# ScalarE's order in every second step of an attention pipeline: gates ahead of half of the exponents, one exponent ahead of the keys, eleven at the end

## The chip, the cores and the metric

One Trainium2 chip, one of its cores. The metric is device time in microseconds (us): the median of several executions of the kernel. A profile is a trace of one execution; it has its own time, which is a little longer than the median.

## What is computed

A batch of 8 sequences of 512 tokens with 128 features goes through a causal attention with a layer norm, then through a network of six layers, then through another layer norm. Each layer is an attention over windows of 32 tokens (each query sees its own window and the one ahead of it) with 16 heads of 64, and a feed-forward part with an exact GELU gate:

```python
def attn_layer(x, Wqkv, qs, ksc, Wo):
    qkv = x @ Wqkv
    q, k, v = jnp.split(qkv, 3, -1)              # then 16 heads of 64
    q = l2norm(q) * qs
    k = l2norm(k) * ksc
    q = q * cos * scale + rotate_half(q) * sin * scale
    k = k * cos * inv + rotate_half(k) * sin * inv
    out = local_attention(q, k, v)               # softmax over 64 slots of two windows
    return out @ Wo

def ffn_layer(x, g, bln, W1, b1, W2, b2):
    xn = (x - mu) / jnp.sqrt(var + 1e-05) * g + bln
    hg = xn @ W1 + b1
    a, gate = jnp.split(hg, 2, -1)
    return a * jax.nn.gelu(gate, approximate=False) @ W2 + b2

for i in range(DEPTH):                           # DEPTH = 6
    x = attn_layer(shift_tokens(x), Wqkv[i], q_scale[i], k_scale[i], Wo[i]) + x
    x = ffn_layer(shift_tokens(x), ln_g[i], ln_b[i], W1[i], b1[i], W2[i], b2[i]) + x
```

## The kernel before

The tokens' features stay in the core's own memory through all six layers, and the weights are loaded layer by layer. A sequence is four tiles of 128 tokens, so the six layers are 192 tiles in a row, and one **step** of a software pipeline takes in one tile and works on five: the newest tile is projected and rotated (stage 0), the one before it is transposed into keys and queries (stage 1), the next is scored and exponentiated (stage 2), the next applies its probabilities to the values (stage 3), the oldest goes through the output projection (stage 4). The feed-forward part of a pair of tiles is spread over two steps as well: its mean and its down projection lie in even steps, its up projection, its gate and its variance in odd steps. So time repeats in **pairs** of an even and an odd step.

Each engine has its program written out by hand, in a fixed order. The engines meet at semaphores only, and an engine that waits holds back all that stands behind the wait in its own program. The names that matter here:

- `exponents` (ScalarE): the softmax's exponentials of stage 2. A tile has 16 heads, in two halves of eight (`par` 0 and 1); one activation of 128x64 per head reads the scores `ps` and writes the probabilities `pr`. A half waits for its row maxima (`max_done`). `exp_done` is raised at the end of a half, and everyone who waits for it waits for both halves.
- `gate` (ScalarE): the three GELU activations `gl` of odd steps, each behind its part of TensorE's up projection (`mm1_done`). `hidden` (VectorE) multiplies them into `hh`.
- `turned` (ScalarE): evacuates TensorE's transposes from the PSUM pair `pt`, first the keys `kT`, later the queries `qT`.
- `square` (ScalarE): squares of the projections, `sq`; VectorE's `rotate` of the same chunk waits for it.
- `turn` (TensorE): transposes the rotated tile `rt` into `pt`. The up projection writes the same `pt`, so in odd steps the transposes of the keys wait until VectorE's `hidden` has read the two parts of it that lie in `pt`:

```python
up_read = None if even or not fed[1] else f * FC - 1
...
elif up_read is not None:
    pe.wait_ge(h_done, up_read)
```

- `score` (TensorE): opens each step with stage 2's scores. It waits for `qT` of the step before (`qk_evac`).

ScalarE holds the function table of one of Exp and Gelu at a time; the compiled program has an `ACT_TABLE_LOAD` wherever an activation needs the other table. Copy and Square run under both.

Of the kernel before, what the change touches and what calls it, by code (L numbers as in the profile page):

```python
# [38 lines left out]
PAIRS = HEADS // 2  # L39
# [12 lines left out]
def build(nc, x, qw, kw, vw, wqkv, wo, w1, w2, lp, qks, rope, ident, masks, out):  # L52
    ctx = ExitStack()
    with ctx:
# [3 lines left out]
        def sem(name):  # L58
            return ctx.enter_context(nc.semaphore(name))
# [140 lines left out]
        max_done = sem("max_done")  # L200
        exp_done = sem("exp_done")
# [50 lines left out]
        def halves_of(two):  # L252
            return two[:, :, :].rearrange("p a (i t) -> p i a t", t=HALF)
# [6 lines left out]
        def apart(eng):  # L260

            eng.sem_inc(passed, 1)
# [4 lines left out]
        def live(part, j):  # L267

            if part == "first":
                return [j >= d for d in range(5)]  # L270
            if part == "loop":
                return [True] * 5
            return [j < d for d in range(5)]
# [5 lines left out]
        def sequence(g, back):  # L279

            return ((g + (B - back)) & (B - 1)) * SKEW
# [57 lines left out]
        def copied(pair):  # L339

            return (pair + 1) * COPIES
# [584 lines left out]
        def _(act):  # L926
# [4 lines left out]
            def round_weights(l, c):  # L931

                at = slice(c * INNER, (c + 1) * INNER)
                act.wait_ge(w_load[c % 2], l * 16 + 16 if c == 1 else l * 32 + (32 if c == 2 else 16))
                apart(act)
                act.activation(w_hi[:, at], w_in[:, c % 2, :], ACT.Copy).then_inc(w_high, 1)

            def round_up(l):

                act.wait_ge(w1_load, l * 16 + 16)  # L940
                apart(act)
                act.activation(w1_hi[:, :], w1_s[:, :], ACT.Copy).then_inc(w1_high, 1)
# [38 lines left out]
            def stage(slot, at):  # L981

                act.activation(x_hi[:, slot * P:(slot + 1) * P], xs_all[:, bass.ds(at, P)], ACT.Copy).then_inc(xt_ready, 1)

            def square(j, t, part, cs):
                for c in cs:
                    if c % 2 == 0 and (part != "first" or j > 0):
                        act.wait_ge(ss_ready, t * 2 + c // 2 - 1)
                    act.wait_ge(u_done, t * QC + c + 1)
                    act.activation(sq[:, c, :], pu[:, c % 2, :], ACT.Square).then_inc(sq_done, 1)  # L990

            def values(j):
                act.activation(v[:, j % 2, :, :], pu[:, :, :], ACT.Copy).then_inc(v_evac, 1)

            def exponents(j, t, par):

                act.wait_ge(max_done, t * 2 + par + 1)
                for c in range(PAIRS):
                    e = act.activation(pr[:, j % 2, c, par, :], ps[:, par, c * SLOTS:(c + 1) * SLOTS], ACT.Exp,  # L999
                                       bias=mx[:, j % 2, par, c:c + 1], accum_out=rs[:, j % 2, c, par:par + 1])  # L1000
                e.then_inc(exp_done, 1)

            def turned(j, t, cs):

                g = cs[0] // 2
                act.wait_ge(tr_done, t * 2 + g + 1)
                dst = qT[:, j % 2, :, :] if g else kT[:, :, j % 2 * P:(j % 2 + 1) * P]
                act.activation(dst.rearrange("p i (a t) -> p i a t", t=HALF), halves_of(pt), ACT.Copy).then_inc(qk_evac, 1)  # L1008

            def gate(f, c):  # L1010

                m = FROWS[c]
                act.wait_ge(mm1_done, f * FC + c + 1)
                apart(act)
                to = (pt[0:m, 0, :], pt[0:m, 1, :], px[0:m, 1, :])[c]
                act.activation(gl[0:m, c, :], to[:, PART:2 * PART], ACT.Gelu, bias=b1_s[0:m, FC + c:FC + c + 1])\  # L1016
                    .then_inc(gelu_done, 1)

            def round_normed(f):

                act.wait_ge(xn_done, f + 1)
                apart(act)
                act.activation(xn_hi[:, :], xn[:, :], ACT.Copy).then_inc(xn_high, 1)

            def attention_step(part, j, g, fed, role):
                t = g * NT + j
                has = live(part, j)
                at = [(j - d) % NT for d in range(5)]
                even = j % 2 == 0
                f = g * 2 + j // 2 - 4  # L1030
                if has[0] or j == 0:
                    if j % 2 == 0:
                        act.wait_ge(x_ready, g * 4 + j + 2)
                    stage(j % 2, sequence(g, 0) + j * P)
                if has[4]:
                    if j == 0:
                        act.wait_ge(wo_load, ((g - 1) >> 3) * 16 + 16)
                    act.wait_ge(ot_done, t - 3)
                    act.activation(oT[:, at[4] % 2, :, :].rearrange("p i (a t) -> p i a t", t=HALF), halves_of(pt), ACT.Copy)\  # L1039
                        .then_inc(ot_evac, 1)  # L1040
                if has[3]:
                    act.wait_ge(pt_done, t - 2)
                    act.activation(pT[:, :, :].rearrange("p i (a t) -> p i a t", t=HALF), halves_of(px), ACT.Copy)\
                        .then_inc(pt_evac, 1)
                if has[0]:
                    square(j, t, part, (0, 1))
                if role == "last" and j == 3:
                    round_weights((g >> 3) + 1, 0)
                early = part == "first" and j == 1
                if has[2]:  # L1050
                    exponents(at[2], t - 2, 0)
                if not even and fed[1]:
                    for c in range(FC):
                        gate(f, c)
                if early:
                    square(j, t, part, (2, 3))
                if has[1]:
                    turned(at[1], t - 1, (0, 1))
                if has[0] and not early:
                    square(j, t, part, (2, 3))  # L1060
                if role == "last" and j == 3:
                    round_weights((g >> 3) + 1, 1)
                if role == "second" and j == 3:
                    round_up(g >> 3)
                if even and fed[1]:
                    round_normed(f)
                if has[2]:
                    exponents(at[2], t - 2, 1)
                if has[1]:
                    turned(at[1], t - 1, (2, 3))  # L1070
                if has[1]:
                    if part != "first" or j > 1:
                        act.wait_ge(vs_done[j % 2], copied(g * 2 + (j - 2) // 2))
                    act.wait_ge(vu_done, t * 2)
                    values(at[1])
                if role == "first" and j == 0:
                    round_weights(g >> 3, 2)

            def finish(g, h, fed):

                if fed[1]:
                    round_normed(g * 2 + h - 4)
                    for c in range(FC):
                        gate(g * 2 + h - 4, c)

            pipeline(act, attention_step, finish, True)

            act.wait_ge(x_ready, B * 4 + DEPTH * PARTS * 2)
            with act.Fori(0, B // 2) as i:
                for par in range(2):  # L1090
                    at = i * (2 * SKEW) + par * SKEW
# [356 lines left out]
```

## Time and profile before

| | |
|---|---|
| median of 3 runs | 3518.69 us (3516.15 to 3523.04) |
| the profiled execution | 3525.99 us, its span 3524.2 us |
| busy in the span | PE 87%, DVE 80%, ACT 79%, POOL 64% |
| chain that ended last | PE 52%, ACT 37%, issue 8%, DVE 2%, POOL 1% |
| one pair of steps in the steady part | 34.05 us |

PE is TensorE's matmuls, DVE is VectorE, ACT is ScalarE and POOL is GpSimd. No engine is busy all the time; in the chain (the work that set the end, followed back from the last instruction) TensorE and ScalarE take turns. In the rows further down, times are in us from the start of the span; a row of the timeline gives the start, the duration, the engine, the line, the operation, out<-in, and in brackets how long the engine had been idle and who released it. ACT's rows overlap slightly with the ones behind them.

### The profile page before, as it was taken

How to read it: one execution, taken by the hardware profiler on the slowest of the kernel's cores; microseconds unless marked ns; L12 is line 12 of the kernel's file. 1: busy time of each engine (PE TensorE's matmuls, PEld its weight loads, DVE VectorE, ACT ScalarE, POOL GpSimd, SP SyncE). 2: the span in 40 equal slices, each digit the busy share in tenths (PEclk: the TensorE clock that was granted, in tenths of full speed). 3: DMA queues.
4: the chain of work that ended last, by engine and by line, in shares of the span. 5: the costliest groups of instructions: out<-in, count | busy, mean ns of one | idle time of the engine just before them, and what ended most of it. 6: DMA issues, size and time to landing. Idle time of an engine off the chain costs nothing.

```text
span 3524.2 us, 179889 instructions
## 1 busy us (share of the span) xinstructions
PE 3052.8 (87%) x71952; PEld 2488.7 (71%) x71952; DVE 2813.7 (80%) x5988; ACT 2787.9 (79%) x8799; POOL 2256.1 (64%) x2481
## 2 busy tenths in 40 slices
PE   6798888889888888988888888988888888988884
PEld 4577777777777777777777777777777777777763
DVE  4688888888888788888888888878888888888864
ACT  4488888888888888888888888888888888888882
POOL 2376666766666766666766666676666676666651
PEclk9899999999999999999999999999999999999996
DMA  2021111112111112111112111122111111211110
GB/s 84 16 60 48 45 45 45 52 52 71 45 45 45 51 52 65 52 45 45 51 51 65 45 46 47 50 56 61 50 45 45 46 52 52 67 47 45 45 46 24
DMA packets 112922, 175.90 MB, mean 50 GB/s; under 512 B 27280, under 2 KB 33680, under 8 KB 112784
## 3 DMA queue, kind: packets, MB, share of 16 engines
q1 hardware_dynamic: 112784, 174.41, 18.4%
q8 instruction: 44, 0.72, 0.1%
q14 instruction: 94, 0.77, 0.1%
HBM read 21.22 MB, written 2.10 MB: 7 GB/s over the span
## 4 chain that ended last, share of the span: by engine, by line
PE 52%; ACT 37%; issue 8%; DVE 2%; POOL 1%; DMA 0%; DVEq 0%; ACTq 0%; SPq 0%; POOLq 0%
ACT pr L999 18%; PE ps L686 9%; PE pu L697 7%; PE pt L722 7%; PE pu L699 5%; PE pu L698 5%; ACT qT L1008 5%; PE px L782 5%; PE px L805 3%; ACT L999 3%; PE ps L679 3%; ACT L1016 3%; ACT sq L990 3%; PE px L722 3%; ACT gl L1016 2%
## 5 line engine op out<-in xcount | busy, mean ns | idle before, releaser
L999 ACT ACTIVATE pr<-ps,mx 128x64 f32<-128x64 f32 x3072 | 915.6, 331 | 1.4
L581 POOL TENSOR_TENSOR rt<-rt,rn 128x512 f32<-128x512 f32 x768 | 777.4, 1043 | 200.4 <-DVE rn L1197 193.4
L999 ACT ACTIVATION_READ_ACCUMULATOR pr<-ps,mx 128x1 f32 x3072 | 688.1, 224 | 0.0
L571 POOL TENSOR_TENSOR rt<-rt,tmp 128x512 f32<-128x512 f32 x384 | 502.5, 1330 | 154.7 <-DVE tmp L1167 154.7
L1166 DVE TENSOR_TENSOR rt<-pu,tab 128x512 f32<-128x512 f32 x768 | 526.4, 685 | 69.9 <-ACT sq L990 60.8
L990 ACT ACTIVATE sq<-pu 128x512 f32<-128x512 f32 x768 | 458.4, 598 | 118.6 <-PE pu L699 86.6
L697 PE MATMUL pu<-w_hi,x_lo 128*128 128x512 f32 x1152 | 523.9, 455 | 10.7 <-POOL x_lo L508 6.1
L1167 DVE TENSOR_TENSOR tmp<-pu,tab 128x512 f32<-128x512 f32 x768 | 523.1, 681 | 0.0
L558 POOL TENSOR_TENSOR rt<-rt,tmp 128x512 f32<-128x512 f32 x384 | 479.5, 1270 | 48.0 <-DVE tmp L1167 47.6
L1174 DVE TENSOR_REDUCE ss<-sq 128x16 f32<-128x1024 f32 x384 | 465.5, 1212 | 3.0
L698 PE MATMUL pu<-w_lo,x_hi 128*128 128x512 f32 x1152 | 461.3, 400 | 0.0
L699 PE MATMUL pu<-w_hi,x_hi 128*128 128x512 f32 x1152 | 461.2, 400 | 0.0
L722 PE MATMUL pt<-idn,rt 64*128 64x64 f32 x6144 | 277.9, 230 | 156.3 <-DVE hh L1232 154.1
L1008 ACT ACTIVATE kT<-pt 128x1024 f32<-128x1024 f32 x192 | 197.7, 1029 | 246.7 <-PE pt L722 246.5
L782 PE MATMUL px<-oT,wo_s 128*128 128x128 f32 x3072 | 382.7, 278 | 0.0
L1203 DVE TENSOR_REDUCE mx<-ps 128x8 f32<-128x512 f32 x384 | 247.4, 686 | 169.1 <-PE ps L686 163.5
L722 PEld LDWEIGHTS pt<-idn,rt 64*128 64x128 f32 x6144 | 230.4, 141 | 205.8 <-issue 174.2
L782 PEld LDWEIGHTS px<-oT,wo_s 128*128 128x128 f32 x3072 | 366.8, 192 | 5.4
L1039 ACT ACTIVATE oT<-pt 128x1024 f32<-128x1024 f32 x192 | 196.9, 1026 | 217.9 <-PE pt L722 217.5
L686 PEld LDWEIGHTS ps<-kT,qT 64*32 64x32 f32 x24576 | 277.9, 106 | 100.8 <-issue 87.6
L686 PE MATMUL ps<-kT,qT 64*32 64x64 f32 x24576 | 341.3, 225 | 3.4 <-issue 3.4
L762 PE MATMUL px<-v,pT 64*32 64x64 f32 x6144 | 326.4, 226 | 0.0
(150 smaller groups left out, 7127.9 us busy)
## 6 DMA issues: line engine op xcount, KB each, us to landing
vw<-v SPq DMA_DIRECT2D x768, 64.0 KB, 2.0
vw<-v SPq DMA_DIRECT2D x384, 128.0 KB, 2.3
vwx<-v SPq DMA_DIRECT2D x384, 128.0 KB, 2.4
w_in<-wqkv SPq DMA_DIRECT2D x20, 512.0 KB, 3.8
wo_s<-wo SPq DMA_DIRECT2D x6, 512.0 KB, 3.5
w_s<-w SPq DMA_DIRECT2D x7, 341.0 KB, 4.5
out<-x SPq DMA_DIRECT2D x8, 256.0 KB, 2.3
w_b<-w SPq DMA_DIRECT2D x6, 192.5 KB, 2.3
```

What stands on the lines that cost most here:

```text
L571: pool.tensor_tensor(rt[:, j % 2, c, :], rt[:, j % 2, c, :], tmp[:, c, :], ALU.add).then_inc(rope_done, 1)
L581: pool.tensor_tensor(r, r, per_head(rn[:, j % 2, c, :]), ALU.mult).then_inc(norm_done, 1)
L686: mm = nc.tensor.matmul(ps[w * i:w * i + w, par, c * SLOTS:(c + 1) * SLOTS], qT[row:row + DH, j % 2, c, w * i:w * i + w], keys(row, c, j % ...
L697: nc.tensor.matmul(pu[:, g, :], lo, w_h, start=True, stop=False)
L698: nc.tensor.matmul(pu[:, g, :], hi, w_l, start=False, stop=False)
L699: nc.tensor.matmul(pu[:, g, :], hi, w_h, start=False, stop=True).then_inc(done, 1)
L722: mm = nc.tensor.transpose(pair[:, g, i * HALF:(i + 1) * HALF], tile_of(i, rows), idn[rows, rows])
L782: mm = nc.tensor.matmul(px[:, 0, 0:P], wo_s[:, c, :], oT[:, j % 2, c, :], start=(c == 0), stop=(c == PAIRS - 1))
L990: act.activation(sq[:, c, :], pu[:, c % 2, :], ACT.Square).then_inc(sq_done, 1)
L999: e = act.activation(pr[:, j % 2, c, par, :], ps[:, par, c * SLOTS:(c + 1) * SLOTS], ACT.Exp, bias=mx[:, j % 2, par, c:c + 1], accum_out=r ...
L1166: dve.tensor_tensor(heads8(r), heads8(u), table(k, j), ALU.mult)
L1167: dve.tensor_tensor(halves(tmp[:, c, :]), halves(u)[:, :, ::-1, :], table(k + 1, j).rearrange("p h (a d) -> p h a d", a=2), ALU.mult).then ...
```

## The change

ScalarE's program alone is changed, and there only the order in odd steps with a feed-forward part (`gated`). The eight exponents of the first half stood in one run ahead of the three gates. Now four of them stand ahead of the gates, one stands between the gates and the keys' evacuation, and three stand behind the squares, directly ahead of the eight of the second half.

```diff
-            def exponents(j, t, par):
-
-                act.wait_ge(max_done, t * 2 + par + 1)
-                for c in range(PAIRS):
+            def exponents(j, t, par, heads=range(PAIRS)):
+
+                if heads[0] == 0:
+                    act.wait_ge(max_done, t * 2 + par + 1)
+                for c in heads:
                     e = act.activation(pr[:, j % 2, c, par, :], ps[:, par, c * SLOTS:(c + 1) * SLOTS], ACT.Exp,
                                        bias=mx[:, j % 2, par, c:c + 1], accum_out=rs[:, j % 2, c, par:par + 1])
-                e.then_inc(exp_done, 1)
+                if heads[-1] == PAIRS - 1:
+                    e.then_inc(exp_done, 1)
...
+                gated = not even and fed[1]
                 if has[2]:
-                    exponents(at[2], t - 2, 0)
-                if not even and fed[1]:
+                    exponents(at[2], t - 2, 0, range(4) if gated else range(PAIRS))
+                if gated:
                     for c in range(FC):
                         gate(f, c)
+                if gated and has[2]:
+                    exponents(at[2], t - 2, 0, range(4, 5))
                 if early:
                     square(j, t, part, (2, 3))
...
                 if even and fed[1]:
                     round_normed(f)
+                if gated and has[2]:
+                    exponents(at[2], t - 2, 0, range(5, PAIRS))
                 if has[2]:
                     exponents(at[2], t - 2, 1)
```

What this makes of ScalarE's program in an odd step. Before, from the squares of the first two chunks to the evacuation of the queries:

```order
-L990 ACTIVATE sq<-pu 128x512 x2
-L999 ACTIVATE pr,rs<-ps,mx 128x64 x8
-L1016 ACT_TABLE_LOAD
-L1016 ACTIVATE gl<-pt,b_s 128x256 x2
-L1016 ACTIVATE gl<-px,b_s 85x256
-L1008 ACTIVATE kT<-pt 128x8x128
-L990 ACTIVATE sq<-pu 128x512 x2
-L999 ACT_TABLE_LOAD
-L999 ACTIVATE pr,rs<-ps,mx 128x64 x8
-L1008 ACTIVATE qT<-pt 128x1024
```

The same stretch now (the changed file has seven more lines, so L1016 is L1018, L1008 is L1010 and L999 is L1000):

```order
+L990 ACTIVATE sq<-pu 128x512 x2
+L1000 ACTIVATE pr,rs<-ps,mx 128x64 x4
+L1018 ACT_TABLE_LOAD
+L1018 ACTIVATE gl<-pt,b_s 128x256 x2
+L1018 ACTIVATE gl<-px,b_s 85x256
+L1000 ACT_TABLE_LOAD
+L1000 ACTIVATE pr,rs<-ps,mx 128x64
+L1010 ACTIVATE kT<-pt 128x8x128
+L990 ACTIVATE sq<-pu 128x512 x2
+L1000 ACTIVATE pr,rs<-ps,mx 128x64 x11
+L1010 ACTIVATE qT<-pt 128x1024
```

The load of the Gelu table moved up by four exponents, and the load of the Exp table moved from behind the squares to directly behind the gates. An odd step has two table loads before and after. The programs of the other engines are the same rows in the same order.

## Rows read from the trace of the kernel before

**Rows 1.** Waits, whole run: who waited for whom; us in total, times, longest.

```profile
ACT kT L1008 <- PE pt L722: 246.5, 185, 2.1
DVE hh L1232 <- ACT gl L1016: 246.3, 98, 5.7
PE pt L722 <- DVE hh L1232: 154.1, 92, 2.6
```

**Rows 2.** Timeline of ACT, an odd step: start, us, what, idle before.

```profile
2013.54 1.30 ACT L990 ACTIVATE sq<-pu 128x512 f32<-128x512 f32 x2 [0.30 <-PE pu L699]
2014.74 0.31 ACT L999 ACTIVATE pr<-ps,mx 128x64 f32<-128x64 f32 x1
...
2015.90 0.34 ACT L999 ACTIVATE pr<-ps,mx 128x64 f32<-128x64 f32 x1
...
2017.23 1.28 ACT L1016 ACT_TABLE_LOAD   x1
2018.53 0.84 ACT L1016 ACTIVATE gl<-pt,b_s 128x256 f32<-128x256 f32 x2
2019.25 0.47 ACT L1016 ACTIVATE gl<-px,b_s 85x256 f32<-85x256 f32 x1
2020.93 1.03 ACT L1008 ACTIVATE kT<-pt 128x1024 f32<-128x1024 f32 x1 [1.22 <-PE pt L722]
2021.86 1.27 ACT L990 ACTIVATE sq<-pu 128x512 f32<-128x512 f32 x2
2023.14 1.28 ACT L999 ACT_TABLE_LOAD   x1
2024.44 0.32 ACT L999 ACTIVATE pr<-ps,mx 128x64 f32<-128x64 f32 x1
...
2026.77 1.06 ACT L1008 ACTIVATE qT<-pt 128x1024 f32<-128x1024 f32 x1
```

**Rows 3.** Timeline of PE, the same odd step and the start of the next.

```profile
2014.64 0.28 PE L798 MATMUL pt<-xn_hi,w_hi 128*128 128x256 f32 x1
...
2018.07 0.50 PE L782 MATMUL px<-oT,wo_s 128*128 128x128 f32 x3
2020.18 0.72 PE L722 MATMUL pt<-idn,rt 64*128 64x64 f32 x16 [1.61 <-DVE hh L1232]
...
2025.91 0.40 PE L699 MATMUL pu<-w_hi,x_hi 128*128 128x512 f32 x1
2028.07 0.60 PE L679 MATMUL ps<-band,idb 128*128 x2 [1.76 <-ACT qT L1008]
```

**Rows 4.** Timeline of DVE, the same odd step and the start of the next.

```profile
2019.16 0.88 DVE L1232 SCALAR_TENSOR_TENSOR hh<-pt,b_s,gl 128x256 f32<-128x256 f32 x2 [2.50 <-ACT gl L1016]
...
2021.16 1.22 DVE L1174 TENSOR_REDUCE ss<-sq 128x16 f32<-128x1024 f32 x1
2022.48 0.69 DVE L1166 TENSOR_TENSOR rt<-pu,tab 128x512 f32<-128x512 f32 x1
...
2029.34 0.42 DVE L1197 SCALAR_TENSOR_TENSOR rn<-nt,rn 128x32 f32<-128x32 f32 x1
2031.42 1.29 DVE L1203 TENSOR_REDUCE mx<-ps 128x8 f32<-128x512 f32 x2 [1.67 <-PE ps L686]
```

**Rows 5.** Timeline of POOL, the start of the even step behind it.

```profile
2029.84 4.05 POOL L581 TENSOR_TENSOR rt<-rt,rn 128x512 f32<-128x512 f32 x4
2034.33 1.27 POOL L558 TENSOR_TENSOR rt<-rt,tmp 128x512 f32<-128x512 f32 x1 [0.44 <-DVE tmp L1167]
```

**Rows 6.** Groups by line: count, busy us, mean ns, idle before.

```profile
L999 ACT ACT_TABLE_LOAD x93 | 119.3, 1283 | 1.7
```

**Rows 7.** Windows: length, PE, PEld, DVE, ACT, POOL busy, granted clock, DMA.

```profile
569.13:604.32 35.19, 31.66 (x747) 25.76 (x746) 27.92 (x59) 28.35 (x90) 22.43 (x26) 0.95 0.17 45
2017.23:2051.28 34.05, 30.28 (x746) 24.89 (x746) 28.29 (x59) 28.21 (x90) 22.16 (x26) 1.00 0.17 46
260.00:3393.17 3133.17, 2778.78 (x67714) 2281.60 (x67714) 2581.41 (x5369) 2586.76 (x8211) 2101.69 (x2316) 0.99 0.19 50
```

## The prediction, made before the changed kernel ran

> **What bounds the kernel now.** I read the list of waits first. It shows three large waits that hang together: VectorE waits 246.3 us for the gates, TensorE then waits 154.1 us, in 92 places, for what VectorE makes of them (`hh`), and ScalarE waits 246.5 us in all steps for TensorE's transposes ahead of `kT` [rows 1]. It is one loop: in an odd step ScalarE waits for transposes that wait for its own gates.
>
> Then I read one odd step on the timelines. On ScalarE [rows 2], eight exponents start at 2014.74; the Gelu table is loaded at 2017.23, the gates end at 2019.25 + 0.47 = 2019.72, ScalarE is idle for 1.22, evacuates `kT` at 2020.93, squares, loads the Exp table at 2023.14, and does the second eight exponents up to `qT` at 2026.77. Apart from that one wait it never stops between 2013.54 and `qT`. On TensorE [rows 3] the output projection ends at 2018.57, the transposes of the keys start only at 2020.18, idle 1.61 for `hh`; from there TensorE runs without a stop to 2025.91 + 0.40 = 2026.31 and is then idle for 1.76 until `qT` lets it open the next step at 2028.07. On VectorE [rows 4] the wait ahead of `hh` is 2.50, and the next step's maxima wait 1.67 for the scores. So an odd step's end is set by ScalarE's `qT`, and the only slack in ScalarE's chain to it is the 1.22 ahead of `kT`. The even step that follows starts with TensorE's scores, 1.30 behind the start of `qT`, and TensorE's fixed order carries it from there.
>
> **The change part by part.** Nothing is added or removed: the same sixteen exponents, three gates and two table loads per odd step, in another order. I follow the clock of the step in the rows.
>
> *Gates earlier.* Four exponents take 2015.90 − 2014.74 = 1.16 [rows 2]. With four of them behind the gates, the Gelu load starts at 2017.23 − 1.16 = 2016.07. The load waits for the first part of the up projection, whose last matmul ends at 2014.64 + 0.28 = 2014.92 [rows 3]: 1.15 in hand, so no new wait. The gates end at 2018.56. VectorE, idle for 2.50 there, takes them 1.16 earlier. TensorE's transposes can start at 2020.18 − 1.16 = 2019.02, later than the output projection's end at 2018.57, so they move by the whole 1.16 and end at 2019.74; 0.45 of the 1.61 wait is left.
>
> *The fifth exponent and the reload between gates and keys.* The Exp load now starts right behind the gates, as it started 0.01 behind the squares before: 2018.57. Its first exponent follows 2024.44 − 2023.14 = 1.30 later, at 2019.87, and `kT` one exponent (0.29) later, at 2020.16 [rows 2]. The transposes would have allowed 2020.93 − 1.16 = 2019.77, so `kT` is now late by 0.39 of ScalarE's own work, and yet 0.77 earlier than before. The cover for reload and exponent, 1.21 from 2018.56 to 2019.77, is used up; without that cover the two would cost their 1.60.
>
> *What was behind them.* Squares start 0.93 behind `kT` as before (2021.86 − 2020.93): 2021.09. Their inputs come from TensorE, which is 1.16 earlier. No table load follows them now; exponents follow squares by 2014.74 − 2013.54 = 1.20, at 2022.29. Eleven exponents at (2026.77 − 2024.44) / 8 = 0.29 take 3.20. `qT` starts at 2025.49 instead of 2026.77: **1.28 earlier**. That is the removed idle time of 1.22 and 0.06 of overlap that a busy neighbour gives. TensorE is done with its odd step at 2026.31 − 1.16 = 2025.15, in time for `qT`, so ScalarE still sets the end, and TensorE's wait at the step's end shrinks to about 1.64.
>
> *What moves less than 1.28.* VectorE's rotations wait for the squares: 2022.48 − 0.77 = 2021.71 (VectorE itself would be free at 2021.22, since its sums in the row at 2021.16 come 1.16 earlier) [rows 4]. So the last norm `rn` ends at 2029.76 − 0.77 = 2028.99. The next step's maxima now start at 2031.42 − 1.28 = 2030.14: 1.15 in hand. GpSimd multiplies by the norms from 2029.84 − 0.77 = 2029.07 to 2033.12, and its next addition is wanted at 2034.33 − 1.28 = 2033.05 [rows 5]: 0.07 late, on an engine that has waits behind it. The late exponents of the first half cost nothing: whoever waits for `exp_done` waits for both halves, and the second ends earlier than before.
>
> *The sum.* The Exp load in the middle of a step occurs 93 times [rows 6], once per odd step that changes. 93 × 1.28 = 119 us. The profiled execution would go from 3525.99 to about 3407; the median shown stands 7.3 us below it, so I expect 3518.69 − 119, rounded to 3399. Bounds for a pair: no more than the 1.61 that TensorE waited for `hh`, no less than nothing; I take 1.28 since every term in it is a row's difference.
>
> *The clock.* TensorE's granted clock is 1.00 (2.4 GHz) in a pair of 34.05 us, and 0.95 in one of 35.19, where part of it ran at 1.2 GHz, 1.14 us longer [rows 7]. Over 3133 us it is 0.99. By proportion that is 0.01 × 3133 / (0.05 × 35.19) = 18 such pairs, 20 us. The waits of TensorE get shorter, so this may shrink to nothing or, with other rhythms, double: 20 us to either side. I leave it out of the middle value.
>
> *A rule that speaks against the fifth exponent.* Behind both loads of the step the next activation starts 0.02 us after the load's end (2017.23 + 1.28 to 2018.53, and 2023.14 + 1.28 to 2024.44) [rows 2]. The Trainium skill, ScalarE: Activation LUTs, "What ACT_TABLE_LOAD costs", gives 1283 ns for the load, which the trace agrees with, and a drain of about 1380 ns on top, 2.66 us a switch. By the page's figure (an estimate), if the new place had to pay that drain, `kT` would start at about 2021.5, later than now, and the gain would be gone. No row of this trace shows such a drain, and I go by the rows.
>
> **The rivals.**
>
> *The reload costs more in its new place.* It stands now between gates that VectorE is about to read and an evacuation that TensorE waits for. If `kT` came no earlier than 2020.93, `qT` would come at 2020.93 + 0.93 + 1.20 + 3.20 = 2026.26, 0.51 earlier: 47 us, 3471. Against it: 0.02 us behind each load in the rows. The drain of the skill page above is the extreme of this case.
>
> *The even step follows the rotations, not the queries.* VectorE's and GpSimd's chain comes only 0.77 earlier, and GpSimd's slack there is gone. If that chain set the pace, the gain would be 93 × 0.77 = 72 us, 3447. Against it: 1.15 in hand on VectorE, and 0.07 lost on GpSimd where nobody on the chain waits for it at once.
>
> *No change.* The gates would have to wait for the up projection, or the transposes for something other than `hh`. 1.15 and 0.45 in hand speak against that.
>
> *Slower: TensorE's clock falls once or more in each odd step.* The rhythm of TensorE's waits is new. At 1.14 per fall, the gain is gone from 119 / (93 × 1.14) = 1.1 falls per pair; with two per pair it is 93 × 2.28 − 119 = 93 us slower, 3612. For it: pairs with 0.95 exist. Against it: TensorE's idle time per pair shrinks by 1.28, and the clock is 0.99 over the steady part with longer waits than these. The Trainium skill, TensorE: Matmul & The Clock Gate, "Part 1: The HAM clock gate", has the clock follow how busy the engine has been recently; by that, shorter waits make falls rarer, and no run shows it yet.
>
> **How the numbers follow.** Forecast 0.82; rotations set the pace 0.07; reload dearer 0.04; no change 0.03; clock 0.04, of which three quarters end slower. The forecast's own range is 3399 with 20 us for the clock to either side, 3379 to 3419. It holds about 8 in 10; I move it a little up, 3382 to 3426, since the rivals lie above. Two kernels of this time can be told apart from about 0.2%, 7 us. Faster by more than that 0.94, within it 0.03, slower 0.03.
>
> **What the changed profile would show.** Right: in an odd step no idle time on ScalarE ahead of `kT`, which starts 6.62 us behind the step's first square (2020.16 − 2013.54) instead of 7.39; `hh` waits about 1.3 instead of 2.50; the transposes wait about 0.45 instead of 1.61; `qT` follows the first exponent by 10.75 instead of 12.03; a steady pair takes 32.8 us instead of 34.05; still one Exp and one Gelu load per odd step. Wrong: a gap behind the Exp load; a wait of the Gelu load for the up projection; an even step that got longer, with maxima or GpSimd's additions on the chain; a granted clock clearly below 0.98 in the steady part.

## The result and the profile after

The changed kernel takes 3371.11 us (median of 4 runs, 3366.05 to 3374.21) against 3517.42 for the kernel before (4 runs, 3513.98 to 3523.04): ratio 0.9581, 95% interval 0.9563 to 0.9599. It is 4.2% faster, 146 us. The forecast was 3399 with a range of 3382 to 3426: right in direction and in the main mechanism, too small by 28 us, so that the time lies outside the range; one term of the sum was mis-sized. Run again later beside another kernel it had a ratio of 0.9567 (0.9553 to 0.9582).

The waits of the whole run (who waited for whom: us in total, times, longest) answer to [rows 1]:

```profile
DVE hh L1239 <- ACT gl L1018: 138.0, 99, 6.1
ACT kT L1010 <- PE pt L722: 133.3, 93, 1.9
PE pt L722 <- DVE hh L1239: 43.8, 92, 1.4
```

All three members of the loop shrank, by 108, 113 and 110 us. ScalarE's wait for transposes is now one of even steps alone: 93 times instead of 185.

ScalarE in an odd step, answering to [rows 2] (timeline: start, us, what):

```profile
1929.78 1.30 ACT L990 ACTIVATE sq<-pu 128x512 f32<-128x512 f32 x2 [0.34 <-PE pu L699]
1930.98 0.31 ACT L1000 ACTIVATE pr<-ps,mx 128x64 f32<-128x64 f32 x1
...
1932.27 1.28 ACT L1018 ACT_TABLE_LOAD   x1
1933.56 0.84 ACT L1018 ACTIVATE gl<-pt,b_s 128x256 f32<-128x256 f32 x2
1934.29 0.46 ACT L1018 ACTIVATE gl<-px,b_s 85x256 f32<-85x256 f32 x1
1934.77 1.28 ACT L1000 ACT_TABLE_LOAD   x1
1936.07 0.31 ACT L1000 ACTIVATE pr<-ps,mx 128x64 f32<-128x64 f32 x1
1936.37 1.01 ACT L1010 ACTIVATE kT<-pt 128x1024 f32<-128x1024 f32 x1
1937.28 1.08 ACT L990 ACTIVATE sq<-pu 128x512 f32<-128x512 f32 x2
1938.23 0.33 ACT L1000 ACTIVATE pr<-ps,mx 128x64 f32<-128x64 f32 x1
...
1941.41 1.11 ACT L1010 ACTIVATE qT<-pt 128x1024 f32<-128x1024 f32 x1
```

From the first square to `kT` it is 6.59 us (forecast 6.62, before 7.39), with no idle time in between. From the first exponent to `qT` it is 10.43, where 10.75 was forecast and 12.03 stood before. The stretch is 0.32 shorter than forecast, and 0.25 of that lies between the second pair of squares and the late exponents: squares to exponent took 1938.23 − 1937.28 = 0.95, not 1.20.

TensorE around it, answering to [rows 3]; then VectorE and GpSimd, answering to [rows 4] and [rows 5]:

```profile
1935.22 0.71 PE L722 MATMUL pt<-idn,rt 64*128 64x64 f32 x16 [0.41 <-DVE hh L1239]
...
1937.14 0.39 PE L699 MATMUL pu<-w_hi,x_hi 128*128 128x512 f32 x1
...
1942.76 0.60 PE L679 MATMUL ps<-band,idb 128*128 x2 [1.35 <-ACT qT L1010]
```

```profile
1934.20 0.88 DVE L1239 SCALAR_TENSOR_TENSOR hh<-pt,b_s,gl 128x256 f32<-128x256 f32 x2 [1.30 <-ACT gl L1018]
...
1937.91 0.69 DVE L1173 TENSOR_TENSOR rt<-pu,tab 128x512 f32<-128x512 f32 x1 [0.48 <-ACT sq L990]
...
1946.13 0.69 DVE L1210 TENSOR_REDUCE mx<-ps 128x8 f32<-128x512 f32 x1 [1.00 <-PE ps L686]
...
1945.21 4.05 POOL L581 TENSOR_TENSOR rt<-rt,rn 128x512 f32<-128x512 f32 x4 [0.81 <-DVE rn L1204]
1949.21 1.27 POOL L558 TENSOR_TENSOR rt<-rt,tmp 128x512 f32<-128x512 f32 x1
```

TensorE waits 0.41 for `hh` (forecast 0.45) and 1.35 for `qT` (1.64). VectorE's maxima still wait, 1.00 (1.15); GpSimd starts its addition without idle time, as forecast. The windows below (length, busy times, granted clock) answer to [rows 7]: a pair takes 32.52, and the clock over the steady part is 1.00 instead of 0.99.

```profile
1932.27:1964.79 32.52, 30.37 (x746) 24.86 (x745) 28.21 (x61) 27.95 (x91) 22.33 (x26) 1.00 0.18 48
260.00:3240.00 2980.00, 2770.82 (x67691) 2264.62 (x67691) 2588.77 (x5368) 2559.27 (x8203) 2096.61 (x2314) 1.00 0.20 53
```

The loads of the Exp table are as many as before; the row answers to [rows 6]:

```profile
L1000 ACT ACT_TABLE_LOAD x93 | 119.3, 1283 | 1.7
```

Below, a **clean pair** is a pair of steps in which TensorE kept its full clock and no weights were prepared; it is read as the distance of two Gelu loads. Before it is 34.05 (68 of 91 pairs lie within 0.25 us of it), now 32.50 (73 of 91). 1.55 × 93 = 144 us of the 146 stand in the clean pairs.

### The profile page after: what moved, and what is told of

Same layout as the page of the kernel before. It is cut to its first block, busy times and chain, and to the rows that moved or that the text cites. A ratio compares the mean times of both kernels' runs of the same rounds, so it can differ in the third digit from the quotient of the medians.

```text
span 3367.9 us, 179889 instructions
## 1 busy us (share of the span) xinstructions
PE 3043.9 (90%) x71952; PEld 2471.9 (73%) x71952; DVE 2823.9 (84%) x5988; ACT 2762.6 (82%) x8799; POOL 2253.7 (67%) x2481
## 4 chain that ended last, share of the span: by engine, by line
PE 46%; ACT 37%; issue 12%; POOL 3%; DVE 1%; DMA 0%; ACTq 0%; SPq 0%; POOLq 0%; DVEq 0%
ACT pr L1000 19%; PE ps L686 9%; PE pu L697 5%; PE pt L722 5%; ACT qT L1010 5%; PE px L782 5%; PE pu L699 4%; PE pu L698 4%; ACT sq L990 3%; PE px L805 3%; PE ps L679 3%; ACT L1000 3%; PE px L722 3%; ACT gl L1018 2%; ACT kT L1010 1%
## 5 line engine op out<-in xcount | busy, mean ns | idle before, releaser
L1000 ACT ACTIVATE pr<-ps,mx 128x64 f32<-128x64 f32 x3072 | 916.6, 341 | 1.6 <-DVE mx L1210 0.4
L1000 ACT ACTIVATION_READ_ACCUMULATOR pr<-ps,mx 128x1 f32 x3072 | 722.7, 235 | 0.0
L990 ACT ACTIVATE sq<-pu 128x512 f32<-128x512 f32 x768 | 448.0, 599 | 104.4 <-PE pu L699 79.1
L762 PE MATMUL px<-vw,pT 64*32 64x64 f32 x12288 | 316.8, 224 | 2.7 <-issue 2.7
L762 PEld LDWEIGHTS px<-vw,pT 64*32 64x32 f32 x12288 | 254.9, 105 | 85.1 <-issue 72.3
```

The costliest lines, as they stand in the source:

```text
L762: mm = nc.tensor.matmul(px[w * i:w * i + w, par, c * DH:(c + 1) * DH], pT[row:row + SLOTS, c, w * i:w * i + w], values[:, c * DH:(c + 1) * ...
```

## The experiments

**Theory A**: the gain is ScalarE's idle time ahead of the keys, filled with work that stood behind them; what came on top is a wait inside the second pair of squares, which had hidden in the 1.20. **Rival B**: the gain is the earlier start of the loop of gates, `hh` and transposes. The change does both at once, so each was done alone. The times beside each are that run's median, and the ratio to the kernel before on the same chip with its interval.

### Gates earlier, nothing between (e1)

```diff
-                if gated and has[2]:
-                    exponents(at[2], t - 2, 0, range(4, 5))
...
-                    exponents(at[2], t - 2, 0, range(5, PAIRS))
+                    exponents(at[2], t - 2, 0, range(4, PAIRS))
```

> Four exponents ahead of the gates, none between the gates and the keys, twelve at the end; the Exp table is loaded behind the squares again. Theory A (what counts is ScalarE's idle time ahead of the keys, and this kernel leaves it): the keys come 1.16 us earlier, the four exponents come back behind the squares, so the queries start where they did; pair 34.05 us, time within 10 us of before. Rival B (the loop of gates, hh and transposes is the bound, and its earlier start is the gain): about 93 x 1.16 = 108 us faster than before.

3621.55 us, ratio 1.0298 (1.0282 to 1.0314): 102 us **slower**. Neither theory had that. Its windows (a clean pair, a pair that is not clean, the steady part), then ScalarE's keys and TensorE's wait in a clean pair:

```profile
930.93:964.99 34.06, 30.30 (x746) 24.90 (x745) 27.94 (x61) 28.21 (x91) 22.53 (x26) 1.00 0.18 46
1033.10:1069.33 36.23, 32.47 (x746) 26.41 (x745) 27.97 (x61) 28.20 (x90) 22.68 (x26) 0.91 0.17 43
260.00:3470.00 3210.00, 2855.35 (x67664) 2334.33 (x67663) 2573.41 (x5363) 2580.88 (x8201) 2096.54 (x2312) 0.95 0.18 49
```

```profile
934.63 1.03 ACT L1010 ACTIVATE kT<-pt 128x1024 f32<-128x1024 f32 x1 [1.21 <-PE pt L722]
...
942.96 0.60 PE L679 MATMUL ps<-band,idb 128*128 x2 [2.95 <-ACT qT L1010]
```

The clean pair is 34.06, what theory A said (34.05): ScalarE's idle time ahead of the keys is still 1.21, so nothing is gained, and rival B's 108 us are refuted. But only 31 of 91 pairs are clean. TensorE's two waits of the odd step, 1.61 and 1.76 before, have become 0.41 and 2.95; its clock falls at the long one, and a pair with 0.91 takes 36.23. The granted clock of the whole span is 0.943, where the kernel before had 0.975. Where it falls can be read inside that pair, from the clock of two stretches and from the end of TensorE's wait:

```profile
1036.00:1044.15 8.15, 6.12 (x172) 4.67 (x172) 7.79 (x16) 7.24 (x29) 5.13 (x8) 1.00 0.00 0
1044.16:1050.97 6.81, 5.84 (x164) 4.46 (x165) 1.70 (x8) 3.78 (x5) 4.46 (x5) 0.50 0.30 80
```

```profile
1045.13 1.03 PE L679 MATMUL ps<-band,idb 128*128 x2 [2.95 <-ACT qT L1010]
```

The half clock (0.50) begins at 1044.16, inside the wait that ends at 1045.13, and the first matmuls behind it take 1.03 instead of 0.60. All 58 falls of the clock that this trace has in the six layers begin between 1.7 us ahead of the end of such a wait and 1.6 us behind it.

### The fill alone (e2)

```diff
-                    exponents(at[2], t - 2, 0, range(4) if gated else range(PAIRS))
+                    exponents(at[2], t - 2, 0)
...
-                    exponents(at[2], t - 2, 0, range(4, 5))
+                    exponents(at[2], t - 2, 1, range(1))
...
-                    exponents(at[2], t - 2, 1)
+                    exponents(at[2], t - 2, 1, range(1 if gated else 0, PAIRS))
```

(The two lines of the exponents 5 to 7 are gone.)

> All eight exponents of the first half ahead of the gates as before, the first one of the second half between gates and keys, seven at the end. Theory A: ScalarE has no idle time and no wait for TensorE's second chunk in its squares, as in the changed kernel, so its chain to the queries is 1.56 us shorter; the keys and VectorE's rotations are 0.39 us later than before, which takes back 0.1 to 0.2 a pair: 125 to 145 us faster than before. Rival B: the gates are as late as before, so no gain, or 0.39 a pair lost (36 us slower).

3400.82 us, ratio 0.966 (0.9645 to 0.9674): 119 us faster, four fifths of the whole change's gain, with gates as late as before. Its waits:

```profile
DVE hh L1237 <- ACT gl L1018: 244.1, 98, 5.7
PE pt L722 <- DVE hh L1237: 153.6, 92, 2.6
ACT kT L1010 <- PE pt L722: 132.0, 93, 1.4
```

In these three rows VectorE and TensorE wait as long as in [rows 1]; only ScalarE's wait is halved. So the exponent between gates and keys, with the table reload that it draws there, is the part that pays. The clean pairs run from 32.51 to 32.72 (median 32.65, 0.15 over the changed kernel; up to 0.2 was expected), and the span's clock is 0.973 against 0.980. In a clean pair the 1.61 in front of the transposes is still there, while the 1.76 ahead of the next scores has become 0.17:

```profile
669.96 0.60 PE L679 MATMUL ps<-band,idb 128*128 x2 [0.17 <-issue]
```

The earlier gates are worth the other 28 us or so: 0.15 × 93 = 14 us in the clean pairs, and the rest, by subtraction, in the pairs that are not clean.

### One exponent ahead of the gates (e3, e6, e9)

```diff
-                    exponents(at[2], t - 2, 0, range(4) if gated else range(PAIRS))
+                    exponents(at[2], t - 2, 0, range(1) if gated else range(PAIRS))
...
-                    exponents(at[2], t - 2, 0, range(4, 5))
+                    exponents(at[2], t - 2, 0, range(1, 2))
...
-                    exponents(at[2], t - 2, 0, range(5, PAIRS))
+                    exponents(at[2], t - 2, 0, range(2, PAIRS))
```

> One exponent ahead of the gates, one between, six and eight at the end. ScalarE still has no idle time ahead of the keys, but they come so early that TensorE, held by its output projection, has the second chunk of the projection ready only at 7.3 us behind the step's first square, where ScalarE could take it at 7.1. Theory A (the part of the gain beyond the forecast is the wait for this chunk inside the pair of squares, gone in the changed kernel): the wait is back, first late exponent 1.15 to 1.2 us behind the squares' start instead of 0.95, pair 0.2 longer than the changed kernel's 32.50, about 20 us slower than it (some 126 us faster than before). Rival C (the squares go faster since no table load follows them, or since the engine is busy): still 0.95, pair 32.5, same as the changed kernel (146 us faster than before).

3468.7 us, ratio 0.985 (0.9837 to 0.9864), 98 us slower than the changed kernel instead of 20. First what the run was for, on ScalarE and TensorE of a clean pair (the second square's own row stands between the two others; the TensorE row is the last matmul of the chunk that it reads):

```profile
911.28 1.27 ACT L990 ACTIVATE sq<-pu 128x512 f32<-128x512 f32 x2
...
911.96 0.60 ACT L990 ACTIVATE sq<-pu 128x512 f32<-128x512 f32 x1
...
912.45 0.31 ACT L1000 ACTIVATE pr<-ps,mx 128x64 f32<-128x64 f32 x1
...
911.53 0.39 PE L699 MATMUL pu<-w_hi,x_hi 128*128 128x512 f32 x1
...
917.84 0.60 PE L679 MATMUL ps<-band,idb 128*128 x2 [2.10 <-ACT qT L1010]
```

The second square starts at 911.96, 0.04 behind the end of its chunk at 911.92, and 0.68 behind the first; the exponent follows the first square by 1.17. In the changed kernel the chunk is ready at 1937.14 + 0.39 = 1937.53, the pair of squares ends at 1937.28 + 1.08 = 1938.36, so the second one (about 0.60) started at about 1937.76, only some 0.48 behind the first, and 0.95 is the result. The wait came back where theory A put it, with no table load anywhere near: rival C is refuted. In the kernel before, the same wait is there:

```profile
2022.53 0.60 ACT L990 ACTIVATE sq<-pu 128x512 f32<-128x512 f32 x1
...
2022.10 0.40 PE L699 MATMUL pu<-w_hi,x_hi 128*128 128x512 f32 x1
```

The chunk ends at 2022.50, the square starts at 2022.53. It is there as well in the first pair of squares of that step, from which the forecast took its 1.20:

```profile
2014.25 0.60 ACT L990 ACTIVATE sq<-pu 128x512 f32<-128x512 f32 x1
...
2013.81 0.40 PE L699 MATMUL pu<-w_hi,x_hi 128*128 128x512 f32 x1
```

The chunk ends at 2014.21, and the second square starts at 2014.25, 0.71 behind the first at 2013.54.

The clean pair of this run is 32.73, as expected, but 12 of 91 pairs are clean:

```profile
938.96:971.69 32.73, 30.25 (x747) 24.88 (x746) 28.16 (x60) 28.07 (x90) 22.61 (x26) 1.00 0.18 48
429.46:463.38 33.92, 31.42 (x747) 25.97 (x746) 28.03 (x60) 28.08 (x91) 22.14 (x26) 0.95 0.18 46
260.00:3346.00 3086.00, 2847.84 (x67710) 2341.15 (x67709) 2587.58 (x5371) 2572.28 (x8210) 2096.99 (x2316) 0.96 0.19 51
```

Again TensorE's wait at the end of the odd step is long (2.10), and the clock of the span is 0.947; 74 of its 76 falls in the six layers begin between 0.5 us ahead of the end of this wait and 1.7 us behind it.

**Theory K** says that these losses are the clock's alone, and that it falls because TensorE's waits of an odd step were joined into a long one; **rival L**, that the new orders bring a dependency of their own. To tell them apart, matmuls whose result nobody reads were put into that wait, at the end of TensorE's odd steps, behind the point where their target is free:

```diff
                 if has[1]:
                     project_values(at[1], t - 1, has[0])
+                if has[3] and not even:
+                    pe.wait_ge(on_done, t - 2)
+                    apart(pe)
+                    for _ in range(4):
+                        nc.tensor.matmul(px[:, 0, :], idb[:, :], band[:, 0:1, :].to_broadcast([P, PAIRS, SLOTS]), start=True, stop=True)
```

With four of them (e6):

> The third experiment (one exponent, gates, one, keys, fourteen), with four such unread matmuls in TensorE's wait of 2.10 at the end of odd steps. Theory K: the clock is back at 0.97 or more, nearly all pairs take 32.73. Theory A with it: 0.2 a pair more than the changed kernel, about 3392, some 20 us slower than it. Rival C: as fast as the changed kernel, 3371. Rival L: still near 3469.

3672.09 us, ratio 1.0451 (1.0419 to 1.0482), which tells nothing of the two theories: it ran into something else. The scores' waits with no known releaser, and the queue that brings instructions (packets, MB, share; it has 44 packets in the kernels before and after):

```profile
PE ps L679 <- issue: 248.2, 33, 8.1
...
q8 instruction: 341, 5.59, 0.7%
```

TensorE stands still 33 times for 7 to 8 us (in at most every second pair), and the queue brings 341 − 44 = 297 packets more, nine for each halt. In the trace each halt begins within 0.5 us of the first of its nine. With five of them (e9), beside the changed kernel itself (e10):

> The third experiment's order (one exponent, gates, one, keys, fourteen) with five unread matmuls in TensorE's wait at the end of odd steps instead of the four before, so that TensorE's program has another length and, if that is what the four ran into, is not fetched again in each round. Theory K: the clock is back at 0.97 or more. Theory A: the wait for the second chunk inside the squares stays (1.17 instead of 0.95), pairs of 32.73, 0.2 more than the changed kernel's: about 20 us slower than the changed kernel run beside it, 3392. Rival C (no such wait): as fast as it, 3371. If TensorE's program is fetched again as before: over 3450, and the test says nothing.

> The changed kernel once more, beside the run above on the same chip: 3371, by all theories.

e9 takes 3389.89 us, ratio 0.9609 (0.9594 to 0.9624); e10, the changed kernel, 3375.18 us, ratio 0.9567 (0.9553 to 0.9582). The instruction queue of e9 has 44 packets again. Their windows, e9 and then e10:

```profile
260.00:3270.00 3010.00, 2876.49 (x68372) 2310.30 (x68370) 2593.66 (x5387) 2587.17 (x8244) 2112.43 (x2329) 1.00 0.20 53
```

```profile
260.00:3240.00 2980.00, 2767.93 (x67566) 2259.83 (x67568) 2583.55 (x5354) 2557.54 (x8194) 2096.80 (x2309) 0.99 0.20 53
```

Adding work to TensorE took 79 us off the time of e3 (another chip; the ratios to the kernel before, 0.985 and 0.9609, differ by 85 us) and brought the span's clock from 0.947 to 0.985. What is left is 15 us over the changed kernel: the clean pairs are 32.74 and 32.54, 0.20 × 93 = 19 us, less what the better clock (0.985 against 0.979) gives back. Both theory K and theory A hold here.

### The first experiment with TensorE kept busy (e5)

The same insertion, with six matmuls, on top of e1.

> The order of the first experiment (four exponents, gates, no exponent, keys, twelve exponents), and six matmuls more at the end of each odd step, whose result nobody reads, in TensorE's wait of 2.95 us for the queries; they take about 1.5 us and delay nothing. Theory K (that experiment's loss is TensorE's clock alone, which falls when its waits are joined into one of 2.95): the clock is back at 0.97 or more, all pairs near 34.05, time within 15 us of before. Rival L (the loss is a dependency that the order of the first experiment brings): the time stays near 3620, or grows.

3510.89 us, ratio 0.9975 (0.9965 to 0.9984). The clock of the span is 0.983 (0.943 without the six), and 74 of 91 pairs are clean, at 34.05:

```profile
260.00:3470.00 3210.00, 2960.57 (x69441) 2370.22 (x69439) 2615.09 (x5446) 2629.43 (x8343) 2131.00 (x2359) 0.99 0.19 50
```

How they divide the wait of 2.95, in an odd step with the full clock:

```profile
955.11 1.46 PE L890 MATMUL px<-band,idb 128*128 128x512 bf16 x6 [0.22 <-DVE o L1222]
...
957.84 0.60 PE L679 MATMUL ps<-band,idb 128*128 x2 [1.27 <-ACT qT L1015]
```

Theory K is shown: 111 us of loss were the clock's, and 570 matmuls or so of no use removed them. And with the clock out of the way, "gates earlier" alone is worth 0.25%; the clean pair is as long as before, so that is the better clock.

### Even steps filled too (e4), and TensorE kept busy there (e7, e8)

```diff
                     exponents(at[2], t - 2, 0, range(4) if gated else range(PAIRS))
+                    if even:
+                        exponents(at[2], t - 2, 1, range(2))
...
-                    exponents(at[2], t - 2, 1)
+                    exponents(at[2], t - 2, 1, range(2 if even else 0, PAIRS))
```

> The changed kernel, and in even steps two exponents of the second half moved up from behind the squares to ahead of the keys, where ScalarE is idle for 1.44 us. Theory A carried on: the even step's queries start 0.58 us earlier, TensorE's wait of 0.35 at the end of an even step goes, pair 32.2, some 30 us faster than the changed kernel (176 us faster than before). Rival D (VectorE, which runs without a pause from the even step's maxima to the odd step's, is the even step's bound): the queries come earlier, VectorE's maxima do not, pair 32.5, the same time as the changed kernel.

3317.48 us, ratio 0.9424 (0.9411 to 0.9437): **203 us faster than before and some 50 to 55 faster than the changed kernel**, the best version found. The keys of an even step and its values; and how TensorE goes from the even step's last matmul to the next scores:

```profile
1956.51 1.03 ACT L1010 ACTIVATE kT<-pt 128x1024 f32<-128x1024 f32 x1 [0.85 <-PE pt L722]
...
1962.06 1.02 ACT L993 ACTIVATE v<-pu 128x1024 f32<-128x1024 f32 x1 [0.36 <-PE pu L699]
...
1961.56 0.40 PE L699 MATMUL pu<-w_hi,x_hi 128*128 128x512 f32 x1
1961.80 0.61 PE L679 MATMUL ps<-band,idb 128*128 128x512 bf16 x2
```

TensorE no longer waits at the end of even steps, and ScalarE's values wait for TensorE instead. The clean pair is 31.87, 0.63 shorter, where 0.3 had been expected: the scores used to open 0.35 behind the end of the last matmul, and now they overlap it by 0.16, 0.51 in all. Where the last 0.12 comes from was not followed up. Rival D is refuted: VectorE did not hold the pair at 32.50.

Two unread matmuls in TensorE's remaining wait, for the changed kernel (e7) and for e4 (e8):

> The changed kernel with two unread matmuls in TensorE's wait of 1.35 at the end of odd steps. Theory K: its few falls of the clock become fewer, 0 to 10 us faster than the changed kernel. Rival: the matmuls wait for VectorE's output normalisation, end after the queries are ready, and cost up to 0.3 a pair, 28 us slower.

> The fourth experiment (two exponents of the even step ahead of its keys) with the same two unread matmuls as in the run before: 0 to 10 us faster than 3317 by theory K, up to 28 us slower by its rival.

3374.1 us, ratio 0.9587 (0.9571 to 0.9603), and 3322.45 us, ratio 0.9444 (0.9428 to 0.9459): no gain, with a better clock (0.984 in both, against 0.980). The changed kernel's wait of 1.35 costs it little clock, and the matmuls, which wait for VectorE first, lengthen the clean pair (32.50 to 32.59, and 31.87 to 31.91) by about as much as they save.

## Why the prediction was right and where it was wrong

- *What bounds the kernel*: right that odd steps ended with ScalarE's `qT` and that the large slack was the idle time ahead of `kT`; wrong that "apart from that one wait it never stops" (see the fourth point). That the loop of gates, `hh` and transposes shortens was read rightly too, but e2 shows that it need not: four fifths of the gain come without it.
- *Gates earlier*: 1.16 forecast; `hh` waits 1.30 instead of 2.50, and TensorE 0.41 instead of 1.61: 1.20 earlier. No wait for the up projection appeared.
- *Reload and fifth exponent in the cover*: right. `kT` came 0.80 earlier (0.77 forecast). The new place has no drain behind the load: its exponent starts 0.02 us after its end (1934.77 + 1.28 to 1936.07). That speaks against the 1.38 us that the Trainium skill, ScalarE: Activation LUTs, "What ACT_TABLE_LOAD costs", adds to each switch: no place of this kernel shows it.
- ***What was behind them*: the step that failed.** "Exponents follow squares by 1.20" was read from the first pair of squares, at 2013.54 [rows 2], and carried to the second. But 1.20 is no duration of ScalarE. It holds a wait of the second square for TensorE's second chunk (2014.21 and 2014.25 in the rows under e3). The view does not name this wait: it merges the two squares into one row, and the row of the second alone has no mark of idle time either, since two squares that follow without a wait overlap by some 0.1. The second pair held the same wait before. TensorE's chunk came 1.21 earlier and `kT` only 0.80, so the wait went, and the term measured 0.95. With 0.07 from rows that follow each other a little closer elsewhere, and 0.05 lost in front of the scores (1.35 behind the start of `qT` instead of 1.30), the pair got 1.55 shorter and not 1.28: 0.27 × 93 = 25 us of the 28 that were missing. e3 and e9 bring the wait back, and with it 0.20 to 0.23 a pair.
- *The clock*: left out of the middle value, with 20 us to either side. The steady part went from 0.99 to 1.00 and pairs that are not clean from 23 to 18, a few us in the changed kernel's favour. The range was set around a centre that was 25 us off, and this took the time out of it.
- *The rivals*: the dearer reload, the rotations as the pace and no change did not occur. The slower one, the clock, did not occur in this kernel but is real: e1, one exponent away from it, lost 111 us to it. The condition had been named too vaguely, as a new rhythm; in e1 and e3 the falls begin at the one long wait. Of the two arguments against it, total idle time is no guide: e1 has the same sum of the two waits as the kernel before (3.36 and 3.37) and a lower clock, and e3 has less (2.10), and a lower clock too. The other, that the kernel before keeps its clock with longer single waits, fits the runs.

## What to carry to other kernels

Where an engine waits in a fixed order for a loop that passes through itself, put work of its own that stands behind the wait into it, and count a table reload as such work: that paid more than starting the loop sooner. Before carrying a distance between two rows to another place, ask whether it is the engine's own time or holds a wait; look at the rows one by one where a view merges them, and compare the start of each with the end of what it reads. And look at what a change makes of TensorE's longest single wait, not only at the sum of its waits: an order that leaves the bound where it is can still cost 3%.

## What the runs showed of the hardware

In these runs TensorE's granted clock depends on how its waits are laid out, and not on their sum alone. The odd step's waits (for `hh`, for `qT`), the clock of the whole span, and clean pairs of 91:

| kernel | waits, us | clock | clean pairs |
|---|---|---|---|
| before | 1.61 and 1.76 | 0.975 | 68 |
| changed | 0.41 and 1.35 | 0.980 | 73 |
| e2 | 1.61 and 0.17 | 0.973 | 54 (32.51 to 32.72) |
| e3 | none and 2.10 | 0.947 | 12 |
| e1 | 0.41 and 2.95 | 0.943 | 31 |
| e5 = e1 and six matmuls in the wait | 0.41, then 0.22 and 1.27 | 0.983 | 74 |

The kernel before and e1 have nearly the same sum of waits, and so have e2 and the changed kernel; in both couples the one with the longer single wait has the lower clock. By the count of clean pairs e3 is worse than e1 although its wait is shorter, so the longest wait is a description of these runs and not a rule that they establish.

The Trainium skill, TensorE: Matmul & The Clock Gate, "Part 1: The HAM clock gate", has the clock follow recent activity; the runs agree, and show it with matmuls that do nothing else.

Four matmuls more in TensorE's loop (e6) came with 297 more packets on the instruction queue (341 instead of 44) and 33 halts of 7 to 8 us, each at the start of a run of nine of these packets; five (e9), and six in the order of e1 (e5), did not. Why four and not five stays open.
